# Group 0's norm, choice and placing ahead of group 1's last rows, with rows added on GpSimd and residuals on TensorE

## The edit

- The mixer's residual add moves from VectorE to TensorE: an identity product puts the residual rows into the PSUM bank ahead of the output projection, and ScalarE copies the sum back.
- Scaling and adding of quads 0 to 2 of group 1's rows move from VectorE to GpSimd.
- VectorE does the norm chain of ("x", 2), the choice and the placing of run 2 ahead of the last of ("c", 1) and of the norm chain of ("a", 1), which stand alone now.
- ScalarE's applies of ("x", 2) for quads 0 to 2 move ahead of those of ("a", 1), and quad 0's to VectorE; a tanh takes the place of the exponential in the shares, and the load of the gelu table moves.
- In the last stage there are four parts in place of five, ScalarE applies the norm of the first three and of half the last, and the last part is collected step by step.

```diff
-PARTS = [(0, 4), (4, 8), (8, 12), (12, 14), (14, 16)]
+PARTS = [(0, 4), (4, 8), (8, 12), (12, 16)]
...
+            def add_second_rows(g, *quads):
+                key = ("c", g)
+                pool.wait_ge(proj_ready, 1)
+                for quad in quads:
+                    wait_normed(pool, key, quad)
+                    at = slice(4 * quad, 4 * quad + 4)
+                    settle(nc.gpsimd.tensor_tensor(xn[:, g, at], xn[:, g, at],
+                                                   half_w_bc.unsqueeze(1).to_broadcast([P, 4, D]), ALU.mult))
+                    nc.gpsimd.tensor_tensor(resid[:, g, at], resid[:, g, at], xn[:, g, at], ALU.add).then_inc(rows_added, 1)
...
+            def copy_mixed(g, k):
+                key = ("o", g, k)
+                wait_unit(act, key)
+                freed(nc.scalar.activation(resid[:, g, 4 * k:4 * k + 4, :],
+                                           bank(key).rearrange("p (j c) -> p j c", j=4), ACT.Copy), key)
...
-                nc.scalar.activation(gap_exp[:, r % GROUPS], gap[:, r % GROUPS], ACT.Exp).then_inc(gap_exp_ready, 1)
+                nc.scalar.activation(gap_tanh[:, r % GROUPS], gap[:, r % GROUPS], ACT.Tanh, scale=0.5).then_inc(gap_tanh_ready, 1)
...
+            def start_project(g, k):
+                key = ("o", g, k)
+                wait_bank(pe, key)
+                pe.wait_ge(bias_added, g + 1)
+                nc.tensor.matmul(bank(key), ident[:, :], resid[:, g, 4 * k:4 * k + 4, :].rearrange("p j d -> p (j d)"),
+                                 start=True, stop=False)
...
             def finish_mixer(g):
                 r = GROUPS + g
+                for k in (0, 1, 2):
+                    start_project(g, k)
                 turn_gated(g, 0)
                 turn_gated(g, 1)
                 project(g, 0)
                 turn_gated(g, 2)
+                start_project(g, 3)
                 project(g, 1)
...
+            ranks(2)
             wait_bank(pe, ("aT", 1, 0))
             warm_up(8, bank(("aT", 1, 0)))
-            for k in (0, 1, 2):
-                turn_normed("aT", 1, ("a", 1), k)
-            for k in (0, 1):
-                gate_product(1, k)
-            ranks(2)
+            turn_normed("aT", 1, ("a", 1), 0)
+            turn_normed("aT", 1, ("a", 1), 1)
+            gate_product(1, 0)
+            turn_normed("aT", 1, ("a", 1), 2)
+            gate_product(1, 1)
             turn_normed("aT", 1, ("a", 1), 3)
...
             find_norm(("c", 1), LN_EPS_FFN)
-            add_mixed(0, 0)
-            measure(("x", 2), 0)
-            add_mixed(0, 1)
-            measure(("x", 2), 1)
             apply_norm(("c", 1), 0)
-            scale_rows(("c", 1), 0, 1)
-            add_rows(1, 0, 1)
-            measure(("a", 1), 0, 1)
-            add_mixed(0, 2)
-            measure(("x", 2), 2)
-            scale_rows(("c", 1), 2, 3)
-            add_rows(1, 2, 3)
-            measure(("a", 1), 2, 3)
-            set_ones(1)
-            add_mixed(0, 3)
-            measure(("x", 2), 3)
+            for k in range(QUADS):
+                measure(("x", 2), k)
             split_ones(2)
-            find_two_norms(("x", 2), ("a", 1), LN_EPS_BLOCK)
-            apply_norm(("a", 1), 0)
+            find_norm(("x", 2), LN_EPS_BLOCK)
+            apply_norm(("x", 2), 0)
             choose(2)
+            apply_norm(("c", 1), 3)
             place_slots(2)
             split_low(2, 0)
+            scale_rows(("c", 1), 3)
+            add_rows(1, 3)
+            measure(("a", 1), 3)
+            for k in (0, 1, 2):
+                dve.wait_ge(rows_added, k + 1)
+                measure(("a", 1), k)
+            set_ones(1)
+            find_norm(("a", 1), LN_EPS_BLOCK)
+            apply_norm(("a", 1), 0)
             place_owners(2)
             add_out_bias(1)
             split_low(2, 1, 2, 3)
...
             for k in range(QUADS):
-                add_mixed(1, k)
                 measure(("x", 3), k)
...
-            for part in range(len(PARTS)):
-                finish_part(part)
+            for part in range(len(PARTS) - 1):
+                collect_first(part)
+                if part > 0:
+                    finish_part(part - 1)
+                measure_part(part)
+            collect_first(len(PARTS) - 1)
+            finish_last_part()
```

More of the change, by code:

```diff
@@ L175, in build @@
         lg = sb("lg", [P, EXPERTS, STEPS])
-        t1 = lg[:, EXPERTS - 1, :]
         r1 = sb("r1", [P, EXPERTS, STEPS])
@@ L182, in build @@
         gap = sb("gap", [P, GROUPS, STEPS])
-        gap_exp = sb("gap_exp", [P, GROUPS, STEPS])
+        gap_tanh = sb("gap_tanh", [P, GROUPS, STEPS])
         share = sb("share", [P, GROUPS, 2, STEPS])
@@ L224, in build @@
         gap_ready = sem("gap_ready")
-        gap_exp_ready = sem("gap_exp_ready")
+        gap_tanh_ready = sem("gap_tanh_ready")
         ones_counted = sem("ones_counted")
@@ L242, in build @@
                     for g in range(GROUPS)]
+        part_applied = sem("part_applied")
+        last_gathered = [sem(f"last_gathered{j}") for j in range(*PARTS[-1])]
         stage_used = sem("stage_used")
+        bias_added = sem("bias_added")
+        rows_added = sem("rows_added")
         stats_ready = sem("stats_ready")
@@ L274, in mixer_start @@
             else:
-                first = units(g, ("aT", (0, 1, 2)), ("v", (0, 1))) + [("ranks", 2)]
+                first = [("ranks", 2)] + units(g, ("aT", (0, 1)), ("v", (0,)), ("aT", (2,)), ("v", (1,)))
                 first += units(g, ("aT", (3,)), ("conv", (1,)), ("v", (2, 3)))
@@ L319, in token_rows @@
             return ap[g * TOKENS:(g + 1) * TOKENS, :].rearrange("(p j) d -> p j d", p=P)
-        VECTOR_NORMED = [(("c", 0), 0), (("a", 0), 0), (("a", 0), 1), (("c", 1), 0), (("a", 1), 0)]
+        VECTOR_NORMED = [(("c", 0), 0), (("a", 0), 0), (("a", 0), 1), (("c", 1), 0), (("x", 2), 0), (("c", 1), 3), (("a", 1), 0)]
         SCALAR_NORMED = [(("x", 0), k) for k in range(QUADS)] + [(("x", 1), k) for k in range(QUADS)]
         SCALAR_NORMED += [(("c", 0), k) for k in (1, 2, 3)] + [(("a", 0), 2), (("a", 0), 3)]
-        SCALAR_NORMED += [(("c", 1), k) for k in (1, 2, 3)] + [(("a", 1), k) for k in (1, 2, 3)]
-        SCALAR_NORMED += [(("x", 2), k) for k in range(QUADS)] + [(("x", 3), k) for k in range(QUADS)]
+        SCALAR_NORMED += [(("c", 1), k) for k in (1, 2)] + [(("x", 2), k) for k in (1, 2)]
+        SCALAR_NORMED += [(("a", 1), k) for k in (1, 2, 3)] + [(("x", 2), 3)] + [(("x", 3), k) for k in range(QUADS)]
         SCALAR_NORMED += [(("c", 2), k) for k in range(QUADS)]
@@ L346, in wait_gathered, with part_steps, one_by_one @@
                     eng.wait_ge(gathered[g][part][k], 16 * (PARTS[part][1] - PARTS[part][0]) * times)
+        def part_steps(part):
+            low, high = PARTS[part]
+            return ((low + high) // 2 if part == len(PARTS) - 1 else low), high
+        def one_by_one(r, part, k):
+            return r == RUNS - 1 and part == len(PARTS) - 1 and k == 1
         def parts_of(quad):
@@ L473, in _ @@
                         store_tile(r, i - LAG)
-            stores = [(0, slice(0, STEPS))] + [(1, slice(low, high)) for low, high in PARTS]
+            stores = [(0, slice(0, STEPS))] + [(1, slice(low, high)) for low, high in PARTS[:-1]]
+            (low, high), middle = PARTS[-1], part_steps(len(PARTS) - 1)[0]
+            stores += [(1, slice(low, middle)), (1, slice(middle, high))]
             for n, (g, at) in enumerate(stores):
@@ L546, in gather @@
                                 in_offset=bass.IndirectOffsetOnAxis(ap=slots[:, g, k, j:j + 1], axis=0))\
-                                .then_inc(gathered[g][part][k], 16)
+                                .then_inc(last_gathered[j - low] if one_by_one(r, part, k) else gathered[g][part][k], 16)
             def ssm_constants():
@@ L577, in _ @@
             gather(1)
+            add_second_rows(1, 0, 1, 2)
             for g in range(GROUPS):
@@ L581, in _ @@
             gather(GROUPS + 1)
-            for g in range(GROUPS):
-                wait_gathered(pool, g, 2)
+            wait_gathered(pool, 0, 2)
+            wait_gathered(pool, 1, 2, range(len(PARTS) - 1))
+            wait_gathered(pool, 1, 2, [len(PARTS) - 1], [0])
+            for landed in last_gathered:
+                pool.wait_ge(landed, 16)
         @block.scalar
@@ L620, in apply_norm, with apply_part @@
                     ins.then_inc(normed_s, 1)
+            def apply_part(part, low, high):
+                n = norms.index(("c", 3, part))
+                act.wait_ge(stats_ready, n + 1)
+                for j in range(low, high):
+                    ins = nc.scalar.activation(xn[:, 1, j, :], xn[:, 1, j, :], ACT.Identity,
+                                               bias=shift[:, n, j:j + 1], scale=rstd[:, n, j:j + 1])
+                ins.then_inc(part_applied, 1)
             def split_high(r, *quads):
@@ L635, in turn_rows, with tanh_gap @@
```

(107 more changed lines are left out.)

## What the kernel has to compute

```python
def ffn(x):
    vals, idx = top_k(x @ Wr.T + br, 2)
    w = softmax(vals)
    for e in range(8):
        cw = sum(w * (idx == e), axis=-1)
        out += cw[:, None] * (gelu(x @ W1[e].T + b1[e]) @ W2[e].T + b2[e])
    return layernorm(out + x) * ln_w + ln_b

def mixer(x):
    c = silu(depthwise_conv3(x @ w1_w.T + w1_b))
    return ssm(c) * silu(x @ v1_w.T + v1_b) @ w2_w.T + w2_b

x = x + 0.5 * ffn(layernorm(x))
x = x + mixer(layernorm(x))
x = x + 0.5 * ffn(layernorm(x))
```

## The kernel as it stood

| what | value |
|---|---|
| median of 3 executions | 498.43 us (497.02 to 499.58) |
| the profiled execution | 496.96 us, span 495.2 us |
| PE (TensorE) busy | 351.4 us, 71% |
| DVE (VectorE) busy | 394.3 us, 80% |
| ACT (ScalarE) busy | 286.9 us, 58% |
| POOL (GpSimd) busy | 285.5 us, 58% |
| granted TensorE clock, mean | 0.831 |

### Profiler output for the unedited kernel

How to read it: one execution, slowest core, us unless ns; L and a number is a source line. 1 busy time by engine, 2 the same in 40 slices (tenths; PEclk the granted TensorE clock), 3 DMA queues, 4 the chain that set the end, 5 groups by cost and what they waited for, 6 DMA issues and landing times. The chain is left out here.

```text
span 495.2 us, 13048 instructions
## 1 busy us (share of the span) xinstructions
PE 351.4 (71%) x4667; PEld 336.2 (68%) x4667; DVE 394.3 (80%) x1124; ACT 286.9 (58%) x383; POOL 285.5 (58%) x291
## 2 busy tenths in 40 slices
PE   9692069999899950899648998299999999800000
PEld 8272068999899950799548998289999999700000
DVE  5896939999988989938996656849786689968787
ACT  3645929888788833631606913878888788631000
POOL 6177778770177846875000577677750678747760
PEclk9555569999999995799957999599999999965555
DMA  8944935765376631111000011146664676414230
GB/s 288 392 140 87 344 95 110 157 142 107 71 164 138 140 86 40 47 49 44 0 1 1 24 54 54 45 116 136 150 135 100 132 148 140 109 53 133 74 90 23
DMA packets 85889, 53.98 MB, mean 109 GB/s; under 512 B 56514, under 2 KB 77250, under 8 KB 85314
## 3 DMA queue, kind: packets, MB, share of 16 engines
q1 hardware_dynamic: 77636, 36.35, 27.1%
q0 software_dynamic: 8192, 16.79, 14.4%
HBM read 16.38 MB, written 26.25 MB: 86 GB/s over the span
## 5 line engine op out<-in xcount | busy, mean ns | idle before, releaser
L528 POOL DMA_INDIRECT slot_x<-halves,slots x128 | 137.3, 1073 | 99.3 <-DVE halves L1190 60.6
L544 POOL DMA_INDIRECT stage<-slot_y,slots x128 | 140.2, 1096 | 94.0 <-issue 92.8
L664 ACT ACTIVATE hid<-z_ps,scales 128x1024 f32<-128x1024 f32 x80 | 87.2, 1090 | 38.0 <-PE z_ps L889 34.1
L1337 DVE SCALAR_TENSOR_TENSOR split_buf<-hid,scales,split_buf 128x1024 f16<-128x1024 f32 x40 | 51.3, 1282 | 26.6 <-ACT split_buf L668 20.0
L1337 DVE SCALAR_TENSOR_TENSOR turned<-hid,scales,turned 128x1024 f16<-128x1024 f32 (+1 forms) x40 | 49.2, 1229 | 12.2 <-ACT turned L668 6.4
L887 PE MATMUL z_ps<-tile_x,W 128*128 128x128 f16 x320 | 56.3, 221 | 1.9 <-DMA tile_x<-slot_x 1.9
L904 PE MATMUL y_ps<-W,split_buf 128*128 x320 | 55.7, 219 | 2.7 <-DVE split_buf L1337 2.0
L904 PE MATMUL y_ps<-W,turned 128*128 x304 | 53.1, 219 | 5.1 <-DVE tile_y L1348 5.1
L888 PE MATMUL z_ps<-tile_x,W 128*128 128x128 f16 x320 | 56.2, 220 | 0.0
L889 PE MATMUL z_ps<-tile_x,W 128*128 128x128 f16 x320 | 56.1, 220 | 0.0
L905 PE MATMUL y_ps<-W,split_buf 128*128 x320 | 55.7, 219 | 0.0
(11 more groups left out here) (270 smaller groups left out, 1074.2 us busy)
## 6 DMA issues: line engine op xcount, KB each, us to landing
slot_y<-tile_y SPq DMA_DIRECT2D x76, 128.0 KB
slot_x<-tile_y SPq DMA_DIRECT2D x2, 2560.0 KB, 9.3
resid<-in_x SPq DMA_DIRECT2D x8, 256.0 KB, 9.8
stage<-in_W1T SPq DMA_DIRECT2D x1, 2048.0 KB, 14.2
stage<-in_W2T SPq DMA_DIRECT2D x1, 2048.0 KB, 18.4
slot_x<-halves,slots POOLq DMA_INDIRECT x128, 2.3
stage<-slot_y,slots POOLq DMA_INDIRECT x128, 2.5
vec<-in_vectors SPq DMA_DIRECT2D x1, 1024.0 KB, 10.1
```

The source lines that it names most:

```text
L528: pool.indirect_dma_start(out=slot_x[g], in_=halves[:, g, j, :], in_offset=None, out_offset=bass.IndirectOffsetOnAxis(ap=slots[:, g, k, j: ...
L544: pool.indirect_dma_start(out=stage[:, g, k, j, :], out_offset=None, in_=slot_y[g], in_offset=bass.IndirectOffsetOnAxis(ap=slots[:, g, k, ...
L664: nc.scalar.activation(hid[:, half, :, rows], z_ps[half][:, :, rows], ACT.Gelu, scale=INV1).then_inc(gelu_done, 1)
L1337: nc.vector.scalar_tensor_tensor(hid_lo[tile.slot][:, :, rows], hid[:, half, :, rows], SH, hid_hi[tile.slot][:, :, rows], ALU.mult, ALU.su ...
```

## Timing with the edit

New time over old: 1.0086, so slower.

The changed kernel is slower: 502.47 us (501.33 to 503.97, 6 runs) against 497.27 us (495.29 to 499.58, 6 runs) for the kernel before, a ratio of 1.0086 with a 95% interval of 1.0054 to 1.0119. The profiled execution took 503.97 us, its span is 502.2 us. It is the longest of its six, and the profiled one of before (496.96 us, span 495.2) was among the shorter, so the two traces differ by 7.0 us where the medians differ by 5.2.

The account below looks back on a forecast made before the run. The order of VectorE's work between the two groups' mixers was taken to bound the kernel. Tiles starting about 7.5 us later, less 3.9 us gained in the tail, gave +3.6 us: 502.0 us, range 496.5 to 506.0.

Parts of the forecast that it names:

- The mechanism: Between the two groups' mixers: VectorE's work order bounds the kernel; 9.3 us of group 0's work goes ahead of group 1's norm.
- The earlier scatter: Ahead of run 2's tiles: the scatter gets earlier by far more, but that releases 1.1 us at most.
- The delay of group 1's norm: On VectorE, ahead of group 1's mixer: the norm that starts it comes some 9.5 us later.
- 2 for the warm-up: On TensorE: about 2 us return because warm-up matmuls are no longer in the way.
- The tiles start 7.5 us later: At the start of run 2's tiles: the later norm, less what returns, delays them about 7.5 us.
- the residual products: At each mixer's end: TensorE's four products come partly into the path, VectorE's adds leave it; 1 us later on balance.
- The tail gains 3.9 us: Last stage: one norm chain for four steps, ScalarE applying two; VectorE ends at 488.9 us, 3.9 us less.
- The other side: Group 1's relieved mixer and the earlier scatter absorb the later norm, leaving the tail's gain: 494.5 us; chance of faster 0.14.

## Looking back

### Why the prediction was right

**The forecast.** 502.0 us was forecast, slower by 3.6, and 502.47 was measured, slower by 5.2 by the medians (0.86% by the ratio). The mechanism held; of its terms one was too small. That the two times lie 0.5 us apart is in part luck: the forecast was added to 498.43 us for the kernel before, which came out at 497.27 beside the changed one.

**Main cause: group 0's choice and placing stand ahead of group 1's norm.** VectorE spends about 9 us on the choice, the placing and the first split. Put ahead, they delay the norm that starts group 1's mixer, and TensorE takes up that mixer at 274.99 us, where it began at 264.61 before. With these three steps alone put back behind that norm (and TensorE's ranks for them behind its gate products), TensorE began at 265.67 us and the changed kernel took 494.29 us, 0.94% less than the kernel before, where with them ahead it took 0.86% more. The stretch from the norm that closes group 1's first pass to the norm that starts its mixer went from 31.19 to 22.49 us (20.35 before the change). So the order alone is worth 1.8% by the ratios, or 8.2 us by the times (502.47 and 494.29), and it is the whole of the loss.

**The earlier scatter buys almost nothing.** The prediction gave it 1.1 us at most, and 0.9 came. The slots were ready 9.0 us earlier, but run 2's tiles waited for VectorE's reading of run 3's ranks at 331 us, at the end of the delayed mixer, 17 us after the last scatter was issued (314.35). Before, the warm-up ahead of the tiles had waited for the scatter, at 320.54, and VectorE had read the ranks at 319.3: two chains that end within 1.3 us of each other, so that shortening the scatter's alone can gain 1.3 us at most.

**The delay of group 1's norm: forecast 9.5 us, measured 10.8, counted from the norm that closes group 1's first pass.** The forecast listed the work on VectorE. It did not have that GpSimd, adding the rows taken off VectorE, holds up VectorE's norm chain: two operations on 16 elements per partition took 1.20 and 1.25 us in place of 0.17, together 2.1 us. With GpSimd's third quad moved away they took 0.17 again, and the delay came to 9.5 us (29.84 against 20.35), but at 502.07 us the kernel was not faster clear of the noise. The Trainium skill's page "SBUF — State Buffer", section "Who interferes with whom", says that GpSimd shares a port pair with VectorE, that a `tensor_scalar` can need it, and that whoever issues second is blocked for the whole instruction of the first. This case's trace agrees: the held operations are `tensor_scalar`, and they end 0.02 and 0.04 us after GpSimd's.

**The tiles start 7.5 us later: measured 10.7 in the traces (324.09 to 334.81).** This is the term that was too small, by 3.2 us. 1.4 of them were there already at the norm that closes group 1's first pass, 1.0 of that ahead of group 0's mixer, where the traces of all kernels spread by 2.1 us; and 1.3 lie in the longer delay of the norm. Behind that norm a return of 2.1 us was forecast (2 for the warm-up, 1.1 for the scatter, less 1 for the residual products), and 1.5 came: 1.8 from the warm-up (the norm slipped by 12.2 us, TensorE's first turn of rows by 10.4), 0.9 from the scatter (from the reading of the ranks to the warm-up 0.47 us in place of 1.41), less 1.1 for the residual products (from the last gated output to the next norm 14.59 us in place of 13.45) and 0.1 of small differences. Putting the residual adds back on VectorE left the kernel at 501.79 us, so they are no main cause.

**The tail gains 3.9 us: measured 4.2 in the traces.** From the last gather's issue to VectorE's end it takes 9.03 us in place of 13.24, with one norm chain for the last four steps and half of them applied on ScalarE. Put into the kernel before by itself, the new tail gave 494.70 us, 0.74% less. That it didn't show in the changed kernel is no loss of its own: it was paid away in the middle.

**The other side.** The case against was that ScalarE, relieved of group 0's applies, would let group 1's mixer catch up, for 494.5 us. From group 1's norm to the first tile the changed kernel needed 61.19 us, before 62.68. So 1.5 us were caught up, of 10.8, and even that is little more than the 1.4 us by which this stretch differs between the kernel before and the one with the new tail alone, which have the same code there.

**What stays open.** With choice and placing put back, the changed kernel and the one with the new tail alone (0.9906 and 0.9926) are not separated by their intervals. Whether the rows on GpSimd, the residuals on TensorE, the tanh and ScalarE's new order are worth anything by themselves is not settled.

### What to carry to other kernels

When two chains meet at one start, see which ends last, and by how much, before moving work from behind one to ahead of the other: here the scatter had 1.3 us to give and the mixer's norm came some 9 us later for it. A gain in another stage, like this tail, can hide such a loss, so time each part alone. The engine that takes over work can hold up the one that is relieved, as GpSimd did here for 2.1 us: look for operations whose time is many times their usual one.

### What the runs showed of the hardware

A `tensor_tensor` of 128x512 f32 on GpSimd took 1.27 us, where VectorE took 0.69 us for the same work, and while it ran, single operations of VectorE stood still. They were `tensor_scalar` operations of 16 elements per partition in the changed kernel (1.20 and 1.25 us in place of 0.17). With the residual adds back on VectorE it was a `tensor_tensor` of two SBUF tensors, as its timeline of VectorE shows (0.99 us; 0.19 in the chain of the kernel before):

```profile
249.60 0.99 DVE L1178 TENSOR_TENSOR mean<-st 128x16 f32<-128x16 f32 x1
250.51 0.17 DVE L1179 TENSOR_TENSOR t<-st 128x16 f32<-128x16 f32 x1
```

GpSimd's addition of that run went from 249.28 to 250.55 us. The statistics were not held up: sixteen of them took 3.64 us beside two of GpSimd's operations, and 3.59 us in the changed kernel, where no such operation ran. The same section of the Trainium skill says that VectorE's operations with at most one SBUF input, outside its two-port modes, don't contend; for the statistics this agrees.
